# A third input slot, z of units 4 and 5 in the FFN's bank, unit 1's edge additions on GpSimd, and a new order of calls up to unit 7

**Trace summary.** How to read it: one execution, slowest core, us unless ns; L and a number is a source line. 1 busy time by engine, 2 the same in 40 slices (tenths; PEclk the granted TensorE clock), 3 DMA queues, 4 the chain that set the end, 5 groups by cost and what they waited for, 6 DMA issues and landing times.

```text
span 428.8 us, 6661 instructions
## 1 busy us (share of the span) xinstructions
PE 412.5 (96%) x2195; PEld 348.2 (81%) x2195; DVE 365.4 (85%) x603; ACT 226.9 (53%) x465; POOL 341.0 (80%) x317
## 2 busy tenths in 40 slices
PE   5987799899999999999999999999999999999997
PEld 4987688778888888888888888888888888888885
DVE  2897999999989899899989799999989899983421
ACT  4853665565455273747456364637364465562700
POOL 4042939679677999999999979899979989999920
PEclk9998999999999999999999999999999999999999
DMA  8988256370737375655736290918074371816112
GB/s 322 411 322 339 99 171 235 130 258 4 221 110 280 136 227 197 212 210 157 268 98 226 77 338 27 336 74 293 29 244 179 77 249 39 285 45 230 49 52 98
DMA packets 21608, 78.82 MB, mean 184 GB/s; under 512 B 5688, under 2 KB 5816, under 8 KB 17208
## 3 DMA queue, kind: packets, MB, share of 16 engines
q1 hardware_dynamic: 21272, 76.98, 51.2%
q10 hardware_dynamic: 288, 1.18, 0.8%
HBM read 60.88 MB, written 17.27 MB: 182 GB/s over the span
## 4 chain that ended last, share of the span: by engine, by line
PE 82%; DVE 6%; issue 1%; ACT 0%; DVEq 0%
PE p_f L1158 53%; PE p_conv L1152 19%; PE p_sm L1128 8%; PE p_sm L1137 1%; DVE den L836 1%; DVE c_lo L881 1%; DVE xc L875 1%; DVE prob L827 1%; DVE prob L832 1%; DVE p_sm L844 1%; DVE p_ut L892 0%; DVE prob L840 0%; DVE xc L867 0%; ACT u_sb L616 0%; DVE rden L848 0%
## 5 line engine op out<-in xcount | busy, mean ns | idle before, releaser
L1158 PE MATMUL p_f<-w_ffn,u_hi 128*128 128x512 f32 x512 | 195.7, 392 | 0.0
L1158 PE MATMUL p_f<-w_ffn,u_lo 128*128 128x512 f32 x512 | 194.8, 390 | 0.0
L616 ACT ACTIVATE u_sb<-p_conv,u_bias,cols_sb 128x128 f32<-128x128 f32 x256 | 94.8, 459 | 40.9 <-PE p_conv L1152 38.8
L1158 PEld LDWEIGHTS p_f<-w_ffn,u_lo 128*128 128x128 f32 x512 | 96.2, 188 | 20.5
L1158 PEld LDWEIGHTS p_f<-w_ffn,u_hi 128*128 128x128 f32 x512 | 96.2, 188 | 20.5
L452 POOL TENSOR_TENSOR c_lo<-xc,c_hi 128x516 fp32r<-128x516 f32 (+1 forms) x66 | 82.6, 1262 | 11.9 <-ACT c_hi L606 7.6
L463 POOL TENSOR_TENSOR xn<-xn,bias_n 128x1024 f32<-128x1024 f32 x32 | 76.3, 2403 | 5.4 <-DMA xn<-xn_in_in 5.4
L606 ACT ACTIVATE c_hi<-xc 128x516 fp32r<-128x516 f32 (+1 forms) x68 | 41.2, 609 | 67.5 <-POOL xc L444 61.3
L439 POOL TENSOR_TENSOR xc<-xc,o_c 128x384 f32<-128x384 f32 x60 | 54.3, 905 | 24.5 <-DMA o_c<-o_dram 23.2
L905 DVE TENSOR_TENSOR xn<-p_f,xn 128x512 f32<-128x512 f32 x64 | 43.4, 679 | 23.8 <-PE p_f L1158 23.4
L892 DVE STREAM_TRANSPOSE p_ut<-u_sb 128x512 f32<-128x512 f32 (+1 forms) x68 | 45.8, 680 | 15.8 <-ACT u_sb L616 15.7
(11 more groups left out here) (114 smaller groups left out, 461.4 us busy)
## 6 DMA issues: line engine op xcount, KB each, us to landing
xc<-xc_in_in SPq DMA_DIRECT2D x16, 1032.0 KB, 9.1
xn<-xn_in_in SPq DMA_DIRECT2D x16, 1024.0 KB, 6.9
out<-xn SPq DMA_DIRECT2D x31, 512.0 KB, 7.4
xt<-xt_in_in SPq DMA_DIRECT2D x15, 1024.0 KB, 5.8
o_c<-o_dram SPq DMA_DIRECT2D x15, 256.0 KB
xn<-wq_in SPq DMA_DIRECT2D x4, 512.0 KB, 12.1
xt<-wq_in SPq DMA_DIRECT2D x1, 1024.0 KB, 6.3
xn<-wq_in SPq DMA_DIRECT2D x1, 1024.0 KB, 8.3
```

The costliest lines, as they stand in the source:

```text
L616: ins = eng.activation(u_sb[:, g % 2, i * P:(i + 1) * P], p_conv[g % 2][:, i * P:(i + 1) * P], ACT.Identity, bias=u_bias[:, g, bat:bat + 1 ...
L1158: return mm(p_f[half][:, :], u[:, (k // TU) % 2, r, t * P:(t + 1) * P], w_ffn[:, r, 512 * half:512 * half + 512], **flags)
```

**Old kernel.**

| what | value |
|---|---|
| time, median of 3 | 429.21 us |
| the profiled execution's own time | 430.84 us |
| its span in the profile | 428.8 us |
| PE busy, of the span | 412.5 us, 96% |
| VectorE (DVE) busy | 365.4 us, 85% |
| GpSimd (POOL) busy | 341.0 us, 80% |
| ScalarE (ACT) busy | 226.9 us, 53% |
| chain that ended last | PE 82%, DVE 6%, issue 1% |
| PE's products in 34 to 80.2 us, projection / early conv / full conv / FFN / copies of o / mix | 129 / 48 / 18 / 32 / 64 / 8 |
| spacing of these in the chain: 32 projections / 6 early conv / 6 full conv / 20 FFN / 8 copies / 4 mix | 3.80 / 0.90 / 1.43 / 4.57 / 0.44 / 0.42 us |
| POOL idle in 34 to 80.2 us that ended on c_hi / on the load of o_c | 7.6 / 7.0 us |
| PE idle in 34 to 80.2 us that ended on the load of xt | 2.4 us |

**Reference program.**

```python
# cond: a small net mixes 8 channel matrices for each batch
att = softmax(mlp(cond_128))
y = einsum('boi,bih->boh', einsum('bk,koi->boi', att, weight), x) + (att @ bias_k)[:, :, None]
# attn: 32 heads of 32; every head has the same k and v, so the sum over heads folds into Wq (w3)
q, k, v = y @ Wq + bq, y @ Wk + bk, y @ Wv + bv
x = x + broadcast_heads(softmax(q * k * scale) @ v)
# cond2: grouped conv over positions, 4 groups of 16 channels, 9 taps, plus a context term
c = conv1d(x, conv_weight, groups=4, pad=4) + (cond_128 @ c_weight.T)[:, :, None] + bias
# ffn: 4-bit weights, 1024 x 1024
x = x + c @ (scale * (unpack(packed_weight) - zero_point)).T + ffn_bias
```

**Change tried.** A third slot of xt is added (NXT from 2 to 3), so that unit u's x is loaded once unit u - 3 is projected. The z of units 4 and 5 goes to p_f[1], behind units 2 and 3; only unit 6's stays in p_sm[1]. The edge additions of unit 1 (pass 2) and its first two `c_low` move from VectorE to GpSimd, where all other units' are. In `add_o` the wait for the call before becomes a wait at its own end, and the waits of `c_low` and `x_bias` for later additions go. Units 5 and 6 are projected whole ahead of `linear(0, 0)`. The calls of all engines stand in a new order, written out up to unit 7; the loops begin at 6 or 8. The DMA scratch is set to 2048 bytes.

```diff
-NXT = 2
+NXT = 3
 def z_ps(a):
-            if a in (2, 3):
+            if a in (2, 3, 4, 5):
                 return p_f[1][:, 0:TU * W3]
-            if a in (5, 6):
+            if a == 6:
                 return p_sm[1][:, TU * W3:2 * TU * W3]
 def add_o(p, g):            # gpsimd
-                else:
-                    eng.wait_ge(s_add, added(p, g - 1))
                 eng.tensor_tensor(x4[:, :, :, 0:3], ...)
-                if p == TU:
-                    return
                 eng.tensor_tensor(x4[0:64, :, :, 3], ...)
                 eng.wait_ge(s_add, added(p, g) - 2)
                 eng.tensor_tensor(x0[64:P, :, :, 0], ...)
+                eng.wait_ge(s_add, added(p, g))
 def c_low(p, g):            # gpsimd
-                if p >= TU:
-                    eng.wait_ge(s_add, added(p, min(g + 1, G - 1)))
                 eng.wait_ge(s_ch, G * p + g + 1)
 # vector: gone
-            def add_edges():
-            def c_low(p, g):
 def project(a, t, half):    # tensor
-                    if a in (3, 6):
+                    if a in (3, 4, 5):
                         eng.wait_ge(s_zc, a)
-                    if a == 4:
-                        eng.wait_ge(s_add, TU * G)
-                    if a in (4, 5):
-                        eng.wait_ge(s_o, TU * (a - 3))
+                    if a == 6:
+                        eng.wait_ge(s_o, TU * 2)
 def mix(a):
-                eng.wait_ge(s_zc, a + 1 if a < 2 else 5 if a == 2 else z_before(a))
+                eng.wait_ge(s_zc, a + 1 if a < 3 else z_before(a))
+                if a == 2:
+                    eng.wait_ge(s_add, TU * G)
 def open_bank(k, half):
-                    eng.wait_ge(s_zc, 4)
+                    eng.wait_ge(s_zc, 6)
```

More of the change, by code:

```diff
@@ L266, in added @@
         def added(p, g):
-            return G * p + g + 1 if p <= TU else 3 * G + 3 * (G * (p - 3) + g + 1)
+            return G * p + g + 1 if p < TU else TU * G + 3 * (G * (p - TU) + g + 1)
         def lowered(p, g):
-            return G * p + g + 1 if p < TU else G * p + g - 1
+            return G * p + g + 1
         def rows_of(v, p, g):
@@ L295, in load_x @@
             def load_x(u):
+                if u == 1:
+                    eng.wait_ge(s_w3, 2)
                 if u >= NXT:
@@ L361, in _ @@
             spread_o(1)
-            eng.wait_ge(s_w3, 6)
             load_n(1)
+            store(0)
             load_c(2)
-            load_x(7)
+            load_n(2)
             save_o(2, 0)
             save_o(2, 1)
-            eng.wait_ge(s_w3, 8)
-            load_n(2)
             spread_o(2)
-            store(0)
+            load_c(3)
             load_x(8)
-            load_c(3)
             save_o(3, 0)
+            store(2)
             save_o(3, 1)
+            store(1)
             spread_o(3)
+            load_x(9)
+            load_x(10)
             load_c(4)
-            store(2)
-            store(1)
+            load_n(3)
+            load_x(11)
+            save_o(4, 0)
             store(3)
-            save_o(4, 0)
-            load_n(3)
-            load_x(9)
             save_o(4, 1)
             spread_o(4)
+            load_n(4)
             load_c(5)
-            load_n(4)
             store(4)
-            for i in range(5, NU + 2):
+            save_o(5, 0)
+            save_o(5, 1)
+            store(5)
+            spread_o(5)
+            load_n(5)
+            load_c(6)
+            save_o(6, 0)
+            save_o(6, 1)
+            spread_o(6)
+            store(6)
+            load_c(7)
+            store(7)
+            load_n(6)
+            store(8)
+            save_o(7, 0)
+            save_o(7, 1)
+            store(9)
+            spread_o(7)
+            store(10)
+            load_c(8)
+            load_n(7)
+            load_x(12)
+            save_o(8, 0)
+            save_o(8, 1)
+            spread_o(8)
+            load_x(13)
+            store(11)
+            load_c(9)
+            store(12)
+            load_n(8)
+            for i in range(9, NU + 2):
                 d = i - 2
@@ L394, in _ @@
                     save_o(i, 1)
-                if i - 3 in Z_AT.values() and unit_at(i - 3) + 2 < NU:
-                    load_x(unit_at(i - 3) + 2)
+                if i - 3 in Z_AT.values() and unit_at(i - 3) + NXT < NU:
+                    load_x(unit_at(i - 3) + NXT)
                 if i < NU:
@@ L485, in _ @@
             c_low(0, 0)
+            c_low(0, 1)
             subtract(1, 0)
-            x_bias(0)
-            c_low(0, 1)
             c_low(0, 2)
             subtract(1, 1)
+            x_bias(0)
             c_low(0, 3)
             c_low(1, 0)
+            c_low(1, 1)
             x_o(0)
-            c_low(1, 1)
+            c_low(1, 2)
+            c_low(1, 3)
             x_bias(1)
             x_o(1)
-            c_low(1, 2)
             add_o(2, 0)
             add_o(2, 1)
-            c_low(1, 3)
+            c_low(2, 0)
             add_o(2, 2)
             add_o(2, 3)
+            c_low(2, 1)
+            c_low(2, 2)
             x_bias(2)
+            c_low(2, 3)
+            x_o(2)
             x_bias(3)
-            c_low(2, 2)
-            x_o(2)
             x_o(3)
-            c_low(2, 3)
             add_o(3, 0)
@@ L527, in _ @@
             c_low(4, 2)
+            x_bias(6)
             c_low(4, 3)
-            x_bias(6)
             x_o(6)
             x_bias(7)
-            x_o(7)
-            for p in range(5, NP):
+            add_o(5, 0)
+            add_o(5, 1)
+            c_low(5, 0)
+            add_o(5, 2)
+            add_o(5, 3)
+            x_bias(8)
+            c_low(5, 1)
+            x_o(7)
+            c_low(5, 2)
+            x_bias(9)
+            x_o(8)
+            c_low(5, 3)
+            add_o(6, 0)
+            add_o(6, 1)
+            c_low(6, 0)
+            x_o(9)
+            add_o(6, 2)
+            add_o(6, 3)
+            x_bias(10)
+            c_low(6, 1)
+            c_low(6, 2)
+            x_bias(11)
+            c_low(6, 3)
+            add_o(7, 0)
+            add_o(7, 1)
+            add_o(7, 2)
+            add_o(7, 3)
+            c_low(7, 0)
+            c_low(7, 1)
+            x_o(10)
+            x_bias(12)
+            c_low(7, 2)
+            x_o(11)
+            x_o(12)
+            x_bias(13)
+            c_low(7, 3)
+            x_o(13)
+            for p in range(8, NP):
                 add_o(p, 0)
@@ L704, in _ @@
             z_copy(8)
+            exp(4, 0)
+            exp(4, 1)
             c_high(4, 1)
-            exp(4, 1)
+            u_copy(4, 0)
+            u_high(4, 0)
             c_high(4, 2)
-            u_copy(4, 0)
             c_high(4, 3)
             u_copy(4, 1)
-            u_high(4, 0)
+            u_high(4, 1)
             u_copy(4, 2)
-            u_high(4, 1)
+            exp(5, 0)
+            c_high(5, 0)
             u_copy(4, 3)
             u_high(4, 2)
-            exp(5, 0)
+            z_copy(9)
             u_high(4, 3)
-            for p in range(5, NP):
+            c_high(5, 1)
+            u_copy(5, 0)
+            exp(5, 1)
+            u_high(5, 0)
+            c_high(5, 2)
+            u_copy(5, 1)
+            u_copy(5, 2)
+            c_high(5, 3)
+            u_high(5, 1)
+            exp(6, 0)
+            u_high(5, 2)
+            z_copy(10)
+            c_high(6, 0)
+            u_copy(5, 3)
+            u_high(5, 3)
+            exp(6, 1)
+            c_high(6, 1)
+            u_copy(6, 0)
+            u_high(6, 0)
+            c_high(6, 2)
+            u_copy(6, 1)
+            c_high(6, 3)
+            u_copy(6, 2)
+            u_high(6, 1)
+            exp(7, 0)
+            u_copy(6, 3)
+            u_high(6, 2)
+            c_high(7, 0)
+            c_high(7, 1)
+            u_high(6, 3)
+            c_high(7, 2)
+            exp(7, 1)
+            u_copy(7, 0)
+            c_high(7, 3)
+            u_high(7, 0)
+            u_copy(7, 1)
+            u_high(7, 1)
+            u_copy(7, 2)
+            u_copy(7, 3)
+            exp(8, 0)
+            u_high(7, 2)
+            u_high(7, 3)
+            for p in range(8, NP):
                 a = unit_of(p) + 1
@@ L974, in _ @@
             turn_u(1, 0)
+            turn_u(1, 1)
+            score(2, 0)
+            u_low(1, 0)
+            subtract(2, 0)
             score(2, 1)
-            subtract(2, 0)
-            turn_u(1, 1)
+            u_low(1, 1)
+            turn_u(1, 2)
             subtract(2, 1)
-            u_low(1, 0)
-            add_edges()
             sum_exp(2, 0)
-            c_low(2, 0)
+            turn_u(1, 3)
+            u_low(1, 2)
+            finish(0, 0)
+            u_low(1, 3)
+            times_v(2, 0)
@@ L983, in _ @@
+            finish(0, 1)
+            sum_v(2, 0)
             sum_exp(2, 1)
-            times_v(2, 0)
             times_v(2, 1)
-            c_low(2, 1)
-            turn_u(1, 2)
-            sum_v(2, 0)
+            turn_u(2, 0)
             divide(2, 0)
             sum_v(2, 1)
```

(278 more changed lines are left out.)

144 lines of the change are left out of this document (62 added, 82 removed).

**Effect.** The kernel now needs 1.2% less time.

The changed kernel takes 423.58 us (423.23 to 425.74, 4 runs) beside 429.33 us before (427.57 to 430.35, 4 runs). The ratio is 0.9881, 95% interval [0.9834, 0.9927]. The profiled execution took 423.41 us by its own time, 421.3 us as a span.

A forecast was written before the change was run, and what follows sets the result against it. TensorE was taken to bound the kernel from 80.18 us on, mostly VectorE from 43 to 80 us. 429.2 less 3.9 us is 425.3; with half a microsecond for new waits it predicted 425.8 us, range 421.5 to 429.6 us.

The forecast's parts named there:

- The room ahead of the FFN: Between 34 and 80.2 us TensorE's products need 38.5 of 46.2 us, so about 7.7 us are hidden gaps or waits.
- Half of the room: Of the 7.7 us before 80 us about half, 3.9 us, is won; serial copies, transpositions and splits of unit 0 remain.
- The wait of the FFN for conv pass 1 and project 6: At the FFN's start: it now waits for all of these, one reason for winning only about half of 7.7 us.
- What pays for it: Before 80 us: work moved from VectorE to GpSimd, projections 4 to 6 filling gaps, and TensorE calls moved behind FFN products.
- VectorE's relief: From 43 to 80 us, edges (3.3 us) and two c_low (3.5 us) leave VectorE for GpSimd, 6.8 us in all.
- the early projections: Ahead of the FFN, projections 4 to 6, no longer held by PSUM, fill TensorE's gaps; no separate size given.
- The third payment: Mix 3, project 7 and conv(2, 1) move behind FFN products, giving TensorE work while VectorE ends unit 2; no separate size.
- The way to the other side: Steady part: extra GpSimd work and new order delay conv groups or FFN tiles, about 432 us; slower by over 0.5%: 0.13.
- The half microsecond allowed for new waits: Later in the kernel: half a microsecond added to the forecast time for new waits.

**Why the prediction was right, and which steps were not.**

The prediction was 425.8 us (421.5 to 429.6), faster with a chance of 0.65; 423.58 us was measured. The direction and the range held.

**Main cause.** TensorE is the limit, and what the change took away are its gaps ahead of the steady part. Counted from the start of one product to the start of the next, less the usual distance, they sum to 10.5 us from 23 to 85 us before and to 2.7 us after, while from 85 to 400 us they stay small (1.7 and 2.6 us). That takes three things together: units 4 and 5 projected among the copies of o (which their new place in PSUM allows), unit 1's edges and two c_low on GpSimd, and the FFN products of the second tile placed between the conv groups of unit 1. Put back one at a time, each loses the gain or most of it: with units 4 and 5 projected late the kernel takes 429.85 us, with the edges and the two c_low back on VectorE 428.87 us, with unit 1's conv groups together 430.03 us (there 0.8 us of the 5.1 are left at an undisturbed clock). And two parts put into the kernel before give nothing: 428.36 us with the third slot alone, 429.08 us with the edges, the two c_low and GpSimd's new order. That the three parts are also enough without the rest of the new order was not tried.

**The room ahead of the FFN: right.** The prediction said that from 80 us on TensorE is full and nothing is to be had, and that about 7.7 us lie hidden ahead of that. Of the 10.5 us of gaps, 8.6 us start behind 34 us, where it put them, and most of the rest is the wait for x at 32 us; the first product of the steady stretch is no longer held by unit 2's softmax.

**Half of the room: mis-sized.** The prediction took 3.9 us of the 7.7 and gave half a microsecond back, 3.4 us net. The medians are 5.75 us apart, and the spans at an undisturbed clock 5.1 us. In the two profiled executions the gaps from 23 to 85 us fall by 7.8 us, of which about 1.7 us are the stretch from 35.0 to 38.4 us that the kernel before ran at half clock. The copies of o and the splits were to keep half of the room. They kept little of it, because projections of two whole units now stand between them: with these put late again, the gaps from 23 to 60 us are 8.4 us, and with them early 2.6 us. The wait of the FFN for conv pass 1 and project 6, which the prediction gave as a reason too, did not come: its first product starts at 59.8 us, before at 61.3 us.

**What pays for it: one of the payments does not pay by itself.** The prediction named three: VectorE's relief (6.8 us in the stretch where it is the chain), the early projections, and FFN products ahead of mix 3, project 7 and the second conv group of unit 1, to cover VectorE's softmax. The runs bear out the second. The first does nothing alone: with that relief and a fitting order on GpSimd, unit 2's softmax ended 9 us earlier, at 70.9 us, and the kernel took 429.08 us, as long as before. The chain of waits names the engine that came last; just behind it stood GpSimd, whose additions to unit 1 began when o_c landed at 63.0 us and which feeds the conv groups one by one (in the changed kernel these additions begin at 60.6 us, before at 65.0 us). The third payment is real, but what it covers is GpSimd and not VectorE: with those FFN products taken from between the conv groups, TensorE waited 3.1 us for GpSimd's c_low.

**The third slot.** The prediction gave it no price of its own. The kernel before waits 2.4 us for unit 3's x, until 34.9 us. With three slots and nothing else changed that wait went and 1.7 us of waiting for VectorE's first output came in its place, and the time stayed at 428.36 us. With the loads of the changed kernel held back as with two slots it took 424.94 us, not clearly more than 423.58.

**The way to the other side: it happens, but not to this order.** The prediction's fear was that more work on GpSimd makes conv groups late. With the edges and the two c_low moved and GpSimd's old order kept it did, and worse than priced: 434.85 us and not 432, since two additions to the output, 4.7 us long, stood ahead of a c_low. The changed order puts them behind it. The half microsecond allowed for new waits is there: 0.7 us for c_low ahead of unit 3's conv.

**The clock.** In the profiled execution before, the granted clock fell to 0.5 (1.2 GHz) for 3.4 us at 35.0 us, just behind the wait of 2.4 us for x. Over all its executions, those at a mean clock of 0.988 span some 2 us more than those at 0.999 and above (medians 428.5 and 426.4 us); where the clock fell in the ones not profiled is not known. The changed kernel's profiled execution stays at 1.0 (2.4 GHz) from 18.2 us to 421.0 us. In the nine profiled executions every fall between 20 and 420 us stands inside a wait of TensorE or at most 1.3 us behind one. The Trainium skill, "TensorE: Matmul & The Clock Gate", Part 1, says that the throttled state is the default and that activity releases it, and where the falls stand agrees with it. Not every wait brings a fall: with units 4 and 5 projected late TensorE waited 2.9 us and the clock stayed at 1.0.

**What to carry to other kernels.**

When several engines feed one that is the limit, count that engine's gaps by start-to-start distances (beginning at the same event in each trace), and ask for each gap what other work could stand there: moving work off the engine that the chain names gains nothing if the next feeder ends just behind it. Work that moves to another in-order engine needs that engine's order looked through for calls that can wait, since here two of them cost 6 us. A part of a schedule that gives nothing alone may still be needed: the edges on GpSimd gave nothing in the old order, and taken from the new one they cost 5.3 us. So test parts both ways, added to the old and taken from the new.

**What the runs showed that I had not expected.**

A gap of TensorE can be followed by a lower clock: with unit 1's conv groups together a wait of 3.1 us was followed by 3.4 us at a granted clock of 0.5. But other executions of the same kernel had a mean clock of 0.999 or more, and so had no such fall. The executions at a low mean clock took some 4 us more than those. The profiled one had a second stretch at 0.5, of 6.8 us from 23.4 us, so that these 4 us are not the price of the one wait.

The same VectorE operation, a c_low of unit 1, took very different times by what GpSimd did beside it. With nothing of GpSimd's beside it (the changed kernel with the edges back on VectorE, first line) it took 0.67 us; beside GpSimd's x_bias (the kernel before, second line) it took 2.81 us:

```profile
69.68 0.67 DVE L985 TENSOR_TENSOR c_lo<-xc,c_hi 128x516 fp32r<-128x516 f32 x1
```

```profile
73.53 2.81 DVE L881 TENSOR_TENSOR c_lo<-xc,c_hi 128x516 fp32r<-128x516 f32 x1
```

Beside a c_low of GpSimd and the start of an x_bias it took 1.50 us, and in the kernel before the other call took 0.69 us beside GpSimd's additions, so that not every overlap costs VectorE time. The Trainium skill, "GPSIMD Engine Reference", section 1 (Specifications), says that GpSimd shares its SBUF interfaces with VectorE and contends with VectorE's instructions that have two SBUF inputs, as this one has. The 0.67 and 2.81 us agree with it; on GpSimd the same operation took 1.31 us. By this the 6.8 us that the move took off VectorE may have been in part contention, since in the changed kernel with the edges back the same four calls took 4.4 us.
